# Epsilon as a third group of the variance's statistics, and the second turned block evicted by ScalarE

## The edit

The statistics of a row become three groups of three numbers (count, mean, sum of squares). The third is set once, at the start, to count 0, mean 0 and D x EPS, so that the aggregate gives the variance with EPS in it, and GpSimd reads it directly; the addition goes. The aggregate itself now signals GpSimd. In six layers (L0ca, route, L1a1, L3sa, L3ca, L3ff) ScalarE evicts the second half of the turned rows, and VectorE only the first.

```diff
@@ -122,6 +122,7 @@
 L3FF = Layer("L3ff", "gelu", pre=("L3_xattn_ln3_g", "L3_xattn_ln3_b"), res="L3_xattn_proj_b",
              w1=("L3_xattn_fc_w", 0), w2=("L3_xattn_proj_w", 0), b1=("L3_xattn_fc_b", 0))
 OPEN = [L0CA, L3SA, L3CA, L3FF]
+HALVED = ["L0ca", "route", "L1a1", "L3sa", "L3ca", "L3ff"]
 LAYERS = [L0SA, L0CA, ROUTE, L0LN, L1A1, L1A2, L1FF, L2AT, L3SA, L3CA, L3FF]
 BEFORE = {L.name: LAYERS[i - 1] for i, L in enumerate(LAYERS) if i}
 
@@ -402,7 +403,7 @@
         x, xb, xn = sb("x", [T, D]), sb("xb", [T, D]), sb("xn", [T, D])
         hT = sb("hT", [128, KT, T])
         cT, ctok, cnT = sb("cT", [128, KT, M]), sb("ctok", [T, D]), sb("cnT", [128, KT, T])
-        stats, mv, nrm = sb("stats", [T, 2, 6]), sb("mv", [T, 2, 2]), sb("nrm", [T, 2, 2])
+        stats, mv, nrm = sb("stats", [T, 2, 9]), sb("mv", [T, 2, 2]), sb("nrm", [T, 2, 2])
 
         qT = sb("qT", [128, 8, T])
         qS = sb("q_split", [128, KT, 2, T], F16)
@@ -869,6 +870,11 @@
                         frm = ring_bank(key)
                     if kind == "cols":
                         act.wait_ge(s["cols_in"], 16)
+                    elif kind == "trx" and L.name in HALVED and a[0] == 1:
+
+                        wait_full(act, key)
+                        act.activation(hT[:, 1, :], frm[:, 0:T], ACT.Identity, bias=col(L.pre[1], 1), scale=col(L.pre[0], 1)
+                                       ).then_inc(ring_mark(key), 1)
                     elif kind == "tables":
                         act.wait_ge(s["tables_done"], 1)
                     elif kind == "vce" and L.quant:
@@ -1053,7 +1059,7 @@
                         i = plan.norm[key]
                         pool.wait_ge(s["stat_done"], i + 1)
                         slot = kind == "cl"
-                        pool.tensor_tensor(nrm[:, slot, 1:2], nrm[:, slot, 0:1], neghalf[0:T, :], ALU.pow).then_inc(s["rstd_done"], 1)
+                        pool.tensor_tensor(nrm[:, slot, 1:2], mv[:, slot, 1:2], neghalf[0:T, :], ALU.pow).then_inc(s["rstd_done"], 1)
                     elif kind == "mx" and L.quant:
 
                         n, = a
@@ -1093,6 +1099,9 @@
                     dve.wait_ge(s["dve_chain"], chain[0])
 
                 dve.memset(neghalf[:], -0.5)
+
+                dve.memset(stats[:, :, 6:8], 0.0)
+                dve.memset(stats[:, :, 8:9], D * EPS)
                 dve.memset(euler[:], math.e)
                 dve.memset(PT[:], 0.0).then_inc(s["pad_done"], 1)
                 for st in steps:
@@ -1123,14 +1132,14 @@
                             dve.wait_ge(s["ctok_in"], 16)
                         else:
                             wait_x(dve, L)
-                        link(dve.bn_stats(stats[:, slot, :], src[:]))
-                        link(dve.bn_aggr(mv[:, slot, :], stats[:, slot, :]))
-                        dve.tensor_scalar(nrm[:, slot, 0:1], mv[:, slot, 1:2], EPS, None, ALU.add).then_inc(s["stat_done"], 1)
+                        link(dve.bn_stats(stats[:, slot, 0:6], src[:]))
+                        dve.bn_aggr(mv[:, slot, :], stats[:, slot, :]).then_inc(s["stat_done"], 1)
                         if slot:
                             continue
                         if L is L0LN:
 
                             dve.wait_ge(s["rows_in"], 16)
+                            dve.wait_ge(s["stat_done"], i + 1)
                             link(dve.scalar_tensor_tensor(xn[:], src[:], mv[:, slot, 0:1], row(L.pre[0]), ALU.subtract, ALU.mult))
                     elif kind == "lnx":
 
@@ -1150,6 +1159,8 @@
                     elif kind in ("trx", "ctr"):
 
                         kt, = a
+                        if kind == "trx" and L.name in HALVED and kt == 1:
+                            continue
                         wait_full(dve, key)
                         dst = (cnT if kind == "ctr" else hT)[:, kt, :]
                         if L.pre:
```

## The program it belongs to

```python
def _ln(x, g, b):
    mu = jnp.mean(x, axis=-1, keepdims=True)
    var = jnp.mean(jnp.square(x - mu), axis=-1, keepdims=True)
    return (x - mu) * jax.lax.rsqrt(var + EPS) * g + b      # EPS = 1e-5
...
h = _ln(x, ln1_g, ln1_b)
qkv = _lin(h, attn_qkv_w, attn_qkv_b)
```

## The kernel as it stood

| | before |
|---|---|
| measured, median of 3 (lowest to highest) | 277.73 us (277.36 to 278.99) |
| profiled execution, span of its slowest core (core 2) | 275.0 us |
| spans of the eight cores | 270.7 to 275.0 us |
| TensorE matmul busy | 237.9 us (87%) |
| VectorE busy | 181.2 us (66%), 462 instructions |
| ScalarE busy | 151.4 us (55%), 424 instructions |
| GpSimd busy | 30.3 us (11%), 70 instructions |
| chain that ended last | PE 55%, DVE 16%, ACT 11%, issue 11%, POOL 3%, DMA 2% |

### Profiler output for the unedited kernel

How to read it: one execution, slowest core, us unless ns; L and a number is a source line. 1 busy time by engine, 2 the same in 40 slices (tenths; PEclk the granted TensorE clock), 3 DMA queues, 4 the chain that set the end, 5 groups by cost and what they waited for, 6 DMA issues and landing times.

```text
span 275.0 us, 5490 instructions; the slowest of 8 cores (270.7 to 275.0 us)
## 1 busy us (share of the span) xinstructions
PE 237.9 (87%) x1921; PEld 191.0 (69%) x1921; DVE 181.2 (66%) x462; ACT 151.4 (55%) x424; POOL 30.3 (11%) x70
## 2 busy tenths in 40 slices
PE   3997899889999999974895997998978788899885
PEld 2666578749999999752683866787866555678664
DVE  2556689766889988677758984424563754689630
ACT  2282278824677887539534994436280191279622
POOL 0020200022001000122013440100100100100010
PEclk9999999979999999996759898899999996899999
DMA  6999999967598999997000000000000000000000
GB/s 151 287 248 299 316 301 345 279 191 203 161 257 242 377 312 272 338 309 259 0 2 1 2 2 0 0 1 2 0 2 0 0 4 0 0 2 4 0 2 17
DMA packets 23034, 35.69 MB, mean 130 GB/s; under 512 B 1960, under 2 KB 19568, under 8 KB 22384
## 3 DMA queue, kind: packets, MB, share of 16 engines
q1 hardware_dynamic: 22464, 34.82, 42.2%
q10 hardware_dynamic: 544, 0.52, 0.6%
HBM read 35.23 MB, written 0.11 MB: 129 GB/s over the span
## 4 chain that ended last, share of the span: by engine, by line
PE 55%; DVE 16%; ACT 11%; issue 11%; POOL 3%; DMA 2%; ACTq 0%; POOLq 0%; DVEq 0%
PE ring L649 9%; PE attn_out L837 6%; ACT P L951 6%; PE ring L826 5%; PE turned L735 5%; PE ring L794 4%; PE ring L708 4%; PE ring L817 3%; PE attn_out L801 3%; PE attn_out L771 2%; DVE P_turned L1299 2%; PE ring L716 2%; PE ring L656 2%; DMA attn_w<-in_L_xattn_sa_wq_dram 2%; PE ring L663 2%
## 5 line engine op out<-in xcount | busy, mean ns | idle before, releaser
L951 ACT ACTIVATE P<-ring,negm 112x112 f32<-112x112 f32 (+1 forms) x80 | 34.7, 447 | 23.2 <-DVE negm L1272 22.8
L735 PEld LDWEIGHTS turned<-ident,P 112*125 112x125 f32 (+1 forms) x208 | 28.6, 177 | 15.7 <-DVE P_turned L1299 6.5
L735 PE MATMUL turned<-ident,P 112*125 112x112 f32 (+1 forms) x208 | 36.2, 289 | 3.0 <-DVE P_turned L1299 1.8
L1272 DVE TENSOR_REDUCE negm<-ring 112x1 f32<-112x375 f32 (+1 forms) x44 | 24.3, 560 | 10.6 <-PE ring L716 6.7
L1299 DVE TENSOR_TENSOR P_turned<-turned,P_turned 125x336 f16<-125x336 f32 (+1 forms) x44 | 23.4, 531 | 5.0 <-ACT P_turned L972 4.4
L1056 POOL TENSOR_TENSOR nrm<-nrm,neghalf 112x1 f32<-112x1 f32 x11 | 6.8, 619 | 178.9 <-DVE nrm L1128 178.9
L951 ACT ACTIVATE P<-ring,negm,dmul 112x112 f32<-112x112 f32 (+1 forms) x32 | 17.7, 564 | 8.1 <-POOL negm L1064 8.1
L972 ACT ACTIVATE P_turned<-turned 125x336 f16<-125x336 f32 (+1 forms) x44 | 20.8, 476 | 1.5 <-PE turned L735 1.4
L708 PE MATMUL ring<-keys_context_plain,keys_self 128*112 128x375 f16 x96 | 20.1, 328 | 1.4 <-DVE keys_self L1218 1.4
L993 ACT ACTIVATE hid<-ring 128x448 f16<-128x448 f32 x16 | 8.7, 543 | 19.1 <-PE ring L826 14.5
L625 PE MATMUL turned<-causal,ident 112*112 112x448 bf16 x71 | 19.1, 396 | 0.0
(11 more groups left out here) (199 smaller groups left out, 537.9 us busy)
## 6 DMA issues: line engine op xcount, KB each, us to landing
late_w<-in_L_xattn_e_w_dram SPq DMA_DIRECT2D x12, 1024.0 KB, 13.3
ff_w<-in_L_xattn_e_w_dram SPq DMA_DIRECT2D x2, 1024.0 KB, 14.4
attn_w<-in_L_xattn_e_w_dram SPq DMA_DIRECT2D x2, 1024.0 KB, 8.8
late_w<-in_L_xattn_wkv_dram SPq DMA_DIRECT2D x1, 2048.0 KB, 12.7
ff_w<-in_L_xattn_ff_w_dram SPq DMA_DIRECT2D x1, 2048.0 KB, 13.6
rows<-in_rows_dram SPq DMA_DIRECT2D x1, 1680.0 KB, 13.6
ff_w<-in_L_xattn_ff_w_dram SPq DMA_DIRECT2D x1, 1024.0 KB, 15.9
attn_w<-in_L_xattn_wq_dram SPq DMA_DIRECT2D x1, 1024.0 KB, 13.1
```

The source lines that it names most:

```text
L735: last = pe.transpose(TP[j % 2][0:w, i * T:(i + 1) * T], P[0:T, j % NP, i * w:(i + 1) * w], ident[0:T, 0:T])
L951: last = act.activation(P[0:T, j % NP, cs], frm[0:T, cs], ACT.Exp, bias=negm[:, j % 4, i:i + 1], scale=scale, accum_out=sums[:, parity(L), ...
L1272: dve.tensor_reduce(negm[:, j % 4, 0:L.per], src, AX.X, ALU.max, negate=True).then_inc(s["max_done"], 1)
```

## On the chip

Change in run time: -0.91%.

| | before | after |
|---|---|---|
| measured beside each other, median (lowest to highest) | 277.25 us (275.83 to 278.99) | 274.5 us (273.77 to 275.49) |
| ratio after to before | | 0.9909, 95% interval 0.988 to 0.9937 |
| profiled execution, spans of the eight cores | 270.7 to 275.0 us | 270.1 to 272.5 us |
| VectorE busy, instructions | 181.2 us, 462 | 177.9 us, 447 |
| ScalarE busy, instructions | 151.4 us, 424 | 153.6 us, 430 |

The change gained 2.75 us, where 2.3 were forecast. The time lies in the forecast range.

A forecast was written before the change was run, and what follows sets the result against it. One path through VectorE, GpSimd, TensorE and evictions was taken to set the time at each layer boundary. 1.15 + 1.15 = 2.3 us off 277.7 gave 275.4 us, 8 times in 10 between 274.0 and 277.3.

The forecast's parts named there:

- 1.15 us for the addition of EPS that goes: Layer boundaries: 0.76 us over route, L2at, L3sa, L3ff; 0.30 over L0ca, L1a1; 0.10 in L1a2; nothing in L1ff, L3ca.
- 1.15 us for the second eviction that moves to ScalarE: Turned rows in six layers: ScalarE finishes the second block 0.19 us sooner in each, 1.1 us, perhaps more in L0ca.
- 0.19 us go per boundary: Between aggregate and GpSimd: aggregate ends at 27.07 us, addition at 27.26, so 0.19 us leaves each boundary.
- Nothing comes of it in L1ff and L3ca, because filler matmuls ended later than the rows were ready: Ahead of the turns in L1ff and L3ca: TensorE does not wait for normalised rows, so the removed addition gains nothing.
- Nothing is removed inside the expert stretch: Inside the attention and expert stretches: the change removes nothing there, so the 2.3 us sum does not grow.
- ScalarE evicts such a block in 0.353 us: Second turned block, turned at 28.99: ScalarE evicts it in 0.353 us, done about 29.40 against VectorE's 29.59.
- That is won in six layers: Each of the six layers with the moved eviction gains 0.19 us, 1.1 us together.
- In L0ca VectorE's context eviction moves up by 0.35 us, so a little more may come: L0ca: the projection waits for VectorE's next eviction, which moves up about 0.35 us, so a little more gain may come.
- Another stretch at half clock: Shifted TensorE work makes one more stretch run at half clock: 4 us lost, 279.5 us; no separate chance given.

## Review

### Why the total was right and the steps behind it were not

The prediction added two equal terms, 1.15 us for the addition of EPS that goes and 1.15 us for the second eviction that moves to ScalarE, and came to 275.4 us; 274.5 was measured, inside its range of 274.0 to 277.3. The total held. But the addition gave something in places that were counted as nothing, and the evictions gave no gain of their own.

**The main cause is the addition that left the path from the statistics to GpSimd.** It took 0.153 us and the step to it some 0.04. With it gone, and all evictions left on VectorE, the kernel took 275.6 us (ratio 0.9953, interval 0.9918 to 0.9988), some 1.3 us less. The mean span of the eight cores, over many executions of each kernel, was 272.9 us before and 271.5 with the whole change; with the addition alone gone it was 271.5 as well, so all of the 1.4 us is there without any eviction moved. With a second such addition put in, the kernel took 280.28 us (ratio 1.0095, interval 1.0053 to 1.0138).

Part of the total is luck. The medians differ by 2.75 us, the mean cores by 1.4. Some 0.4 to 0.5 more lies in how far the slowest core stands above the mean: 1.9 us before, 1.3 and 1.5 with the whole change (two sets of executions), but 1.95 with the addition alone gone and 1.92 with the addition gone and ScalarE's eviction in route alone. And the kernel before, 277.25 us beside the kernel after, had medians of 276.73 and 276.85 in two larger sets. The prediction had no term for either, and what narrows the distance was not found.

In what follows a turn is the transposition of one 128-column half of the normalised rows, fillers are the matmuls on constants ahead of the turns, and route is the boundary ahead of the experts.

Point by point:

- *0.19 us go per boundary.* The size was nearly right: the time from statistics to normalisation fell by 0.17 to 0.18 us in most layers (1.50 to 1.32 in L3sa), since the aggregate over nine numbers took 0.02 longer (0.20 us). In L1a1, counted with 0.15, it fell by 0.21, and in L1a2, counted with 0.10, by 0.17.
- *Nothing comes of it in L1ff and L3ca, because filler matmuls ended later than the rows were ready.* This failed. The median of L1ff's statistics to its first projection fell from 2.95 to 2.77 us. In L3ca the turns start 0.56 us after the start of the normalisation, before and after. In the trace before, the fillers are shown to end at 233.89 (232.94 + 0.95) and the normalisation at 233.84 (233.43 + 0.41), which looks as if the rows had been ready first. But such an end proves little: in the kernel after, the fillers are shown to end at 231.94 and the turns begin at 231.87. The Trainium skill (Perfetto Trace Analysis, section Tensor Engine Instruction) says that TensorE's end times are estimated, not observed; this overlap agrees. Starts against starts would have shown the turns following the rows.
- *Nothing is removed inside the expert stretch.* This failed too. The context's norm stands in it, with its addition in VectorE's order ahead of a product for the experts. That product started 0.74 us after the context's statistics before and 0.56 after, and from those statistics to the next layer norm's it took 30.06 us before, 29.88 after, and 30.24 with two additions. How the 0.18 passes through the stretch was not traced. The three places that were put at nothing (L1ff, L3ca, the context's norm) are worth 0.17 to 0.18 us each. All ten boundaries together come to 1.8 us where no core is held up otherwise, against the 1.15 of the term; over many executions the mean core kept 1.4 of it.
- *ScalarE evicts such a block in 0.353 us.* It took 0.443 with gain and bias both, where the row of 0.353 had a bias alone, and it starts about 0.12 us after VectorE's first eviction, as the second turn starts 0.13 us after the first. So the pair takes about 0.57 us (0.12 + 0.44) where VectorE took 0.69 for both: 0.12 to 0.13 earlier, not 0.19.
- *That is won in six layers.* This step failed most. Outside route the projections wait for each half by itself: TensorE works on the first half while the second is evicted, and before the change VectorE had the second ready about when TensorE came to it. In the trace a projection's matmul on one half stands as two records (the last layer has 32 records for 8 blocks of outputs times 2 halves), so the second half is read from the third record on.

The last layer before, in narrow windows of core 2; the first matmul row is the first record, the second row the third and fourth:

```profile
264.77 0.38 DVE L1156 TENSOR_SCALAR hT<-ring,cols 128x112 f32<-128x112 f32 x1
...
265.00 0.34 PE L649 MATMUL ring<-hT,late_w 128*128 128x112 f32 x1
...
265.28 0.40 PE L649 MATMUL ring<-hT,late_w 128*128 128x112 f32 x2
...
265.72 0.35 ACT L984 ACTIVATE hid<-ring,cols 128x112 f32<-128x112 f32 x1 [5.61 <-PE ring L649]
```

and after:

```profile
262.14 0.44 ACT L876 ACTIVATE hT<-ring,cols 128x112 f32<-128x112 f32 x1 [4.30 <-PE ring L637]
...
262.56 0.33 PE L650 MATMUL ring<-hT,late_w 128*128 128x112 f32 x1
...
262.84 0.39 PE L650 MATMUL ring<-hT,late_w 128*128 128x112 f32 x2
...
263.26 0.35 ACT L990 ACTIVATE hid<-ring,cols 128x112 f32<-128x112 f32 x1 [0.68 <-PE ring L650]
```

Before, the second half was evicted at 265.15 (264.77 + 0.38), and the third record began at 265.28, 0.28 us behind the first. After, the second half was ready at 262.58, and the third record still began 0.28 us behind the first, at 262.84. The first GELU starts 1.26 us after VectorE's first eviction starts before (264.46 to 265.72), 1.25 after (262.01 to 263.26).

Only route gained. There the kernel has TensorE wait for both halves before the first expert matmul, which starts 0.15 us after the second eviction has ended:

```profile
60.76 0.69 DVE L1156 TENSOR_SCALAR hT<-ring,cols 128x112 f32<-128x112 f32 x2 [0.48 <-PE ring L636]
...
61.60 0.33 PE L826 MATMUL ring<-hT,late_w 128*128 128x112 f32 x1 [0.19 <-DVE hT L1156]
```

Its expert matmuls start 1.04 us after the turns instead of 1.17. (The router layer comes later and reads hT itself; the 16-bit halves that `hs` makes go into the first layer of later experts, L818.)

- *In L0ca VectorE's context eviction moves up by 0.35 us, so a little more may come.* The wait was named rightly and the sign was wrong. ScalarE follows the order of its steps. Its eviction of the second turned half was placed ahead of its part of the context values, which it used to finish before the turns; VectorE needs that part. The projection came 1.65 us after the turns instead of 1.39. With ScalarE's context part put first and nothing else changed it was 1.10.

With the evictions alone, the kernel took 277.47 us, ratio 1.0024 (0.9994 to 1.0054): at most 0.06% was gained, not the 0.4% that the term stood for, and the mean span was 273.2 us against 272.9 before. That agrees with the stretches, 0.13 us won in route and 0.25 lost in L0ca.

Why the whole change measured 0.9909 and, once more, 0.9919, while epsilon alone measured 0.9953 and epsilon with the eviction in route alone 0.9949, stays open. The intervals overlap, and the mean cores of all four agree within 0.1 us, so the difference stands in the slowest core's distance from the mean alone.

Another stretch at half clock, the prediction's route to a slower kernel, did not decide the outcome, but such stretches colour a single profile. Between 139 and 143 us cores 2, 4 and 6 of the kernel before had a granted clock of 0.50, and L1a2's first projection came 1.89 us after the turns; on the other five cores, at 0.76 to 1.00, and on all cores after, at 0.80 to 1.00, it came after 1.00 to 1.04. That alone is 0.3 us of the difference of 1.95 us between the profiled mean cores.

### What to carry to other kernels

Where engines hand one value around, a one-element instruction costs 0.18 us each time it stands between them, and folding its constant into data that the neighbouring instruction reads anyway takes that away for 0.02 us. Splitting an eviction over two engines pays only if the consumer waits for the later half, so look for the start of the matmul that reads it, and count how many records one matmul has; and look at what already stands in the second engine's order behind the new instruction. Compare starts with starts on TensorE, and when the time of the slowest core is too coarse for the parts of a change, compare the same stretch on all cores, and the mean of the cores over many executions.

### What the runs showed that was not expected

One boundary differs by 1.5 us between cores that run the same program. In the kernel after, the turns of L0ca start 0.56 us after the start of the normalisation on some cores and 2.1 us after it on others. The windows view of 24.5 to 29 us (length, then busy us and instructions of TensorE, its weight loads, VectorE, ScalarE and GpSimd, granted clock, DMA share, GB/s) has for cores 1 and 3:

```profile
24.50:29.00 4.50, 4.06 (x19) 2.75 (x19) 2.08 (x6) 0.97 (x3) 1.96 (x3) 1.00 0.94 276
...
24.50:29.00 4.50, 4.50 (x16) 3.30 (x15) 1.46 (x4) 0.00 (x0) 2.00 (x3) 0.62 0.97 266
```

The 1.00 and 0.62 are the clock as a share of full speed, 2.4 GHz, so core 3 spent most of the window at the lower of the two levels, 1.2 GHz. Its context projections and filler matmuls stand ahead of the turns in TensorE's order, and TensorE was busy for the whole window (4.50 us, against 4.06 on core 1). On core 3 of the kernel after:

```profile
24.91 3.19 PE L671 MATMUL ring<-attn_w,cT 128*125 128x256 f32 x7
...
26.75 0.41 DVE L1151 TENSOR_SCALAR xn<-x,mv,nrm 112x256 f32<-112x256 f32 x1 [0.75 <-POOL nrm L1062]
...
27.89 1.11 PE L626 MATMUL turned<-causal,ident 112*112 112x448 bf16 x4
...
28.84 0.35 PE L637 MATMUL ring<-ident,xn 112*128 112x112 f32 x2
```

Rows ready at 27.16 were turned at 28.84. On such a core the saving of 0.18 us ahead of this boundary buys nothing: the longest time from the start of the normalisation to the turns was 1.92 us before and 2.10 after. Of the eight cores, the three with a granted clock of 1.00 in this window turned the rows after 0.56 us, and the five with 0.62 to 0.69 after 0.92 to 2.10 us. What brought the lower clock on some cores and not on others was not tried.
